# A smaller constant operand, a sooner start, and three constant products more within the embedding of a two-layer language-model tower

### What does this kernel compute?

```python
def reference(...):
    h = _L0_tok_ref(x, itok, itok, move_table, pp_table, W, b)       # embedding
    h = h + _L0_attn_ref(_layernorm(h), ...)                         # phase attention
    h = h + _L0_ffn_ref(_layernorm(h), ...)                          # 8 experts, top 2
    h = h + _L1_attn_ref(_layernorm(h), ...)                         # 4 layers of linear attention and FFN
    return h + _L1_ffn_ref(_layernorm(h), ...)                       # 8 experts, top 2

def _L0_tok_ref(tokens, pp_used, pp_max, move_table, pp_table, W, b):
    pp_ratio_token = floor(31.0 * (1.0 - minimum(pp_used / maximum(pp_max, 1), 1.0)))
    enc = relu(move_table[tokens])
    pp_enc = pp_table[pp_ratio_token]
    return einsum('btf,ef->bte', concatenate((enc, pp_enc), -1), W) + b
```

### Which lines change?

The tile of ones shrinks from 512 columns to 128, and the product reads it `blocks` times through a broadcast; the stationary operand is the same tile. Five of these products stand at the start in place of four. Three of 256 columns (`blocks=2`) are added: between the two products of the move table, within the pair of the third table, and between the two transposes of the embedding.

```diff
-    4, 3, 1, 1, 3, 9, 4, 3, 1)
+    5, 3, 1, 1, 3, 9, 4, 3, 1)          # WARM_START
...
-        warm = sb("warm", [P, 512], BF16)
+        warm = sb("warm", [P, P], BF16)
...
-            def keep_warm(n, where=junk_ps):
+            def keep_warm(n, where=junk_ps, blocks=4):
 
                 for _ in range(n):
-                    te.matmul(where, warm[:, 0:P], warm[:, :], start=True, stop=True)
+                    te.matmul(where[:, 0:blocks * P].rearrange("p (b c) -> p b c", c=P), warm[:, :],
+                              warm[:, :].unsqueeze(1).broadcast_to([P, blocks, P]), start=True, stop=True)
...
             te.matmul(tab_ps[0][:, :], moves[:, 0:P], move_w, start=True, stop=True).then_inc(tab_made, 1)
+            keep_warm(1, blocks=2)
             te.matmul(tab_ps[1][0:VOCAB2, :], moves[:, P:VOCAB], move_w, start=True, stop=True).then_inc(tab_made, 1)
...
             te.matmul(tab_ps[2][0:PPROWS, :], ppR[:, :], pp_w, start=True, stop=False)
+            keep_warm(1, blocks=2)
...
                 te.transpose(emb_ps(j), tile(HT, j), ident[:, :]).then_inc(emb_made[j], 1)
+                if j < NJ - 1:
+                    keep_warm(1, blocks=2)
```

### What does the profiler show before the change?

One profiled execution on the slowest core, in us unless ns is written; L12 is line 12 of the kernel. 1 busy time (PEld: TensorE's weight loads), 2 busy tenths in 40 slices (PEclk: granted clock), 3 DMA queues, 4 the chain that ended last, 5 costly groups with the idle time before them and its releaser, 6 DMA issues.

```text
span 128.5 us, 2293 instructions; the slowest of 8 cores (128.2 to 128.5 us)
## 1 busy us (share of the span) xinstructions
PE 118.3 (92%) x745; PEld 83.6 (65%) x752; DVE 85.0 (66%) x351; ACT 72.9 (57%) x155; POOL 34.0 (26%) x61
## 2 busy tenths in 40 slices
PE   5999999999999999987999899889997999999992
PEld 1573848557666766765877586658685768657751
DVE  6665696879871376878667866876697676451461
ACT  5412699658999924654545281548145515959610
POOL 7947301290039107212400422040404040000000
PEclk9999999999999999999999999999999999999999
DMA  4899999600000000000000000000000000000001
GB/s 68 180 323 273 306 295 359 218 19 0 0 8 0 0 0 0 3 0 5 0 0 0 0 0 5 0 0 0 3 0 5 0 0 0 0 0 3 5 0 41
DMA packets 2368, 6.80 MB, mean 53 GB/s; under 512 B 658, under 2 KB 1202, under 8 KB 1844
## 3 DMA queue, kind: packets, MB, share of 16 engines
q1 hardware_dynamic: 2210, 6.58, 17.2%
q10 hardware_dynamic: 146, 0.07, 0.2%
HBM read 6.52 MB, written 0.13 MB: 52 GB/s over the span
## 4 chain that ended last, share of the span: by engine, by line
PE 69%; DVE 18%; ACT 5%; issue 4%; POOL 1%; ACTq 0%; DVEq 0%
PE PS L1206 11%; PE PS L1218 9%; PE PS L1389 4%; PE PS L1081 4%; PE PS L1035 4%; DVE mom L721 4%; PE PS L1382 3%; PE PS L1054 2%; PE PS L1322 2%; PE PS L1345 2%; DVE Xn L756 2%; DVE var L735 2%; PE PS L1373 2%; PE PS L1193 2%; DVE Cen L736 2%
## 5 line engine op out<-in xcount | busy, mean ns | idle before, releaser
L448 POOL TENSOR_TENSOR rt<-var,power 128x2 f32<-128x2 f32 x28 | 19.1, 696 | 60.9 <-DVE var L735 44.0
L563 ACT ACTIVATE Hd<-PS,moev 128x512 f32<-128x512 f32 x32 | 19.9, 696 | 4.4 <-PE PS L1206 2.9
L1218 PE MATMUL PS<-Hd,w2m 128*64 128x256 f32 x128 | 16.2, 388 | 0.1
L907 DVE SCALAR_TENSOR_TENSOR Tmp<-PS,moev,Wb 128x256 f32<-128x256 f32 x12 | 5.8, 484 | 11.2 <-PE PS L1218 8.6
L1035 PE MATMUL PS<-warm 128*128 128x512 bf16 x33 | 11.1, 441 | 1.8 <-DVE warm L656 1.5
L1218 PEld LDWEIGHTS PS<-Hd,w2m 128*64 128x64 f32 x128 | 8.5, 136 | 5.7 <-ACT Hd L563 1.6
L721 DVE BATCH_NORM_STATS2 mom<-PS 128x6 f32<-128x128 f32 x24 | 7.1, 296 | 7.6 <-PE PS L1389 4.1
L1206 PE MATMUL PS<-SA,w1h 128*128 128x512 f32 x28 | 11.6, 416 | 0.0
L1206 PE MATMUL PS<-SA,w1l 128*128 128x512 f32 x28 | 11.0, 394 | 0.0
L494 ACT COPY XT<-PS 128x128 f32<-128x128 f32 x9 | 2.4, 266 | 11.3 <-PE PS L1081 11.3
L1081 PE MATMUL PS<-ident,Xn 128*128 128x128 f32 x20 | 6.5, 325 | 2.3 <-DVE Xn L756 1.9
(11 more groups left out here) (234 smaller groups left out, 266.5 us busy)
## 6 DMA issues: line engine op xcount, KB each, us to landing
w1r<-in_w1e SPq DMA_DIRECT2D x2, 1024.0 KB, 12.5
w2m<-in_w2e SPq DMA_DIRECT2D x2, 512.0 KB, 13.4
bd<-in_bd SPq DMA_DIRECT2D x1, 1024.0 KB, 12.1
f<-in_f SPq DMA_DIRECT2D x1, 1024.0 KB, 13.4
wa<-in_wa SPq DMA_DIRECT2D x1, 386.5 KB, 3.9
f<-in_f SPq DMA_DIRECT2D x1, 256.0 KB, 13.2
rows<-in_rows SPq DMA_DIRECT2D x1, 256.0 KB, 14.8
early<-in_early SPq DMA_DIRECT2D x1, 157.0 KB, 2.3
```

The costliest lines, as they stand in the source:

```text
L448: gp.tensor_tensor(rt[:, slot, c], var[:, slot, c], power[:, c], ALU.pow).then_inc(done[j], 1)
L563: ac.activation(Hd[:, i % HBUFS, c, :], up_bank(e, c), ACT.Gelu if m == 0 else ACT.Relu, bias=b1a[:, m, e, c:c + 1]).then_inc(up_read, 1)
L1218: ins = te.matmul(down_slot(e)[s * D:(s + 1) * D, :], w2m[m][:, e, c * D:(c + 1) * D], Hd[:, i % HBUFS, c, s * S:(s + 1) * S], start=(c == ...
```

### What were the times without the change?

| | |
|---|---|
| time, median of 3 runs | 130.38 us (130.33 to 130.53) |
| profiled execution: its own time, and its span | 130.26 us, 128.5 us |
| spans of the eight cores | 128.2 to 128.5 us |
| TensorE products busy | 118.3 us (92%), 745 instructions |
| TensorE weight loads | 83.6 us (65%) |
| VectorE, ScalarE, GpSimd | 85.0, 72.9, 34.0 us |
| chain of waits, by engine | TensorE 69%, VectorE 18%, ScalarE 5% |
| constant products (L1035) | 33, 11.1 us busy, 441 ns mean |

### What did the forecast say?

TensorE at 1.2 GHz was taken as the path in the first 12 us. Nearly nothing won at the start, +0.43 us for two products and about 0.1 for the third gave +0.5 us; forecast 130.8 us, range 129.3 to 131.1.

### Did it help?

Change in run time: +0.42%.

The change makes the kernel slower by 0.4%: 130.96 us (median of 8 runs, 130.79 to 131.26) against 130.38 us, ratio of the runs 1.0042 with a 95% interval of 1.0031 to 1.0054. That is +0.58 us. The profiled execution took 131.01 us; its cores span 128.7 to 129.3 us, where they spanned 128.2 to 128.5 us.

A forecast was written before the change was run, and what follows sets the result against it.

The forecast's parts named there:

- The three terms of its sum: First 12 us: two 256-column products in the chain at 0.21 us each, a third between the transposes about 0.1; sum +0.5 us.
- the sooner rise: TensorE's clock rising only a little sooner gives back part of the 0.5 us and ends within the noise.
- Nothing is won at the start: Products begin 0.35 us sooner, a fifth of 0.43 us fills that; token product still starts at 3.4 us, waiting for tok_f.
- The two products in the chain cost 0.21 us each: Two new 256-column products ahead of 1.91 us of embedding products, at 1.2 GHz 0.21 us each: +0.43 us.
- The third pushes the next transpose by 0.1 us: New product between the transposes, ahead of three constant products ending just before Xn is there, delays the next transpose about 0.1 us.
- The clock rises where it did: TensorE's clock rises where it did on the slowest core, after some ten microseconds of nearly unbroken work; condition for +0.5 us.
- The strongest counter-case: Denser start raises every core's clock by about 5 us; some 1.0 us gained, 129.4 us; faster by over 0.2% had 0.33.
- A sooner rise on some cores brings nothing: The slowest core counts, so a clock that rises sooner on only some cores gains nothing.

### Why the prediction came out right, and which of its terms did not

It forecast 130.8 us, slower by 0.4 us, within 129.3 to 131.1; the time was 130.96 us. Direction, size and the reason (a path made longer while the clock stayed low) held. The three terms of its sum (0.21, 0.21 and 0.1 us) did not: the first and third were too large, the second too small by more than half, and by luck they cancelled, 0.5 us forecast and 0.57 us in the trace (0.11, 0.46 and 0.00). The direction was favoured rather than sure: slower by over 0.2% had a chance of 0.47, and the 0.4 us forecast lies a little below the sum of 0.5, on the side of the sooner rise that did not come.

**The main cause.** One constant product of 256 columns, put between the two halves of the third embedding table's accumulation, makes the kernel slower; the rest of the change costs too little for the time to show. Put alone into the old kernel it gave 130.99 us against 130.50 (ratio 1.0043, 1.0029 to 1.0057); the change without it gave 130.56 (ratio 1.0002, 0.9993 to 1.0012). In the trace it lengthens the stretch from the pair's first half to the products behind from 0.56 to 1.03 us in the chain of waits (0.46 us by the starts on one core).

**"Nothing is won at the start": right.** The smaller fill took 0.18 us where 0.15 was estimated, the products began at 1.11 us instead of 1.51, and the token product still started at 3.4 us, since it waits for the token numbers that ScalarE converts: in both kernels it starts 0.14 us after that conversion on every core (3.24 and 3.38 us on core 5; 3.35 and 3.49 on core 1 before). The fifth constant product fills the 0.40 us gained. With the start alone the kernel took 130.47 us against 130.50.

**"The two products in the chain cost 0.21 us each": wrong, the term that failed.** It priced a product by its columns at 1.2 GHz and put the weight loads around it at nothing. The one between the two halves of the move table costs 0.11 us: all three products there use the whole array or nearly so (128*128, 128*128, 128*122), and the weight load of the last one, which stood partly uncovered before, now runs beneath the constant product (the load at 4.57 us, the constant product at 4.56, its own product at 4.78), so that 0.10 of the 0.21 us comes back. The one inside the third table's pair costs 0.46 us: the pair uses a 32x32 corner of the array, and going to the whole array and back uncovers two weight loads, 0.12 and 0.14 us in the chain of waits. With the product on the 32x32 corner, with the same 256 columns, it cost 0.21 us; just ahead of the pair, where one of the two changes of shape is there anyway, 0.33 us.

The Trainium skill, "TensorE: Matmul & The Clock Gate", section "The mechanism" of Part 3, says in its list of what overlaps that a weight load overlaps with products in flight only when their row groups differ; a few lines above it also lets a load run ahead when it goes to the background weight buffer. The traces do not agree with the list: a 32x32 load at 7.17 us ran beneath a product on the same 32 rows, and the 128x122 load at 4.57 beneath one on the same 128 rows. What stayed uncovered were loads for another part or size of the array.

**"The third pushes the next transpose by 0.1 us": wrong, it costs nothing.** The transpose of Xn behind it moved by 0.57 us, just what the first transpose of the embedding had moved; the three constant products that follow still ended at 12.18 us (10.69 + 1.49), ahead of the transpose at 12.27 us, which waits for Xn.

**"The clock rises where it did": right in what it was needed for.** The 16 embedding products took 1.98 us on all eight cores before and after. The rise came in both after them, between about 10.8 us and 13 us or later, differently on each core. The strongest counter-case, that the denser start raises the clock by 5 us on every core, did not come: with 5 constant products at the start it stayed low through the embedding. With 13 constant products in a row, eight more than in the change, the clock did rise on all eight cores before the token product. Estimated from the starts (0.42 us for one at the lower clock, 0.215 at the higher), that was at about 4.4 us on core 4 and 6.5 us on core 1. The embedding then took 4.49 us instead of 6.58 on core 4, which just paid for the delay; the 2.1 us are what the higher clock gave back there, less what TensorE waited there, 0.29 us for VectorE among it. That core was the best of the eight; with its slowest, whose clock fell back, the kernel took 132.12 us in its only run.

The Trainium skill, the same page, section "What's actually happening", says that the moment of the rise depends on where the first products fall in a count that runs freely, and puts the variation at ±500 ns. The runs agree that it varies from core to core with identical work, by more: about 4.4 to 6.5 us with the long start, in one run.

**"A sooner rise on some cores brings nothing": right.** In the change core 5, which rose last, started its first expert's products at 31.08 us, and core 4 at 30.75. Core 5 had the longest span, 129.3 us, while core 1, which rose first, had 128.9.

What stays open: what kind of work lets the clock rise. TensorE's records show it occupied almost without a break from 1.1 us in the change and from 1.5 us before, and the clock stayed low through the embedding. It rose within unbroken full-array bf16 products with the long start; in the change it rose within such products or behind them, on cores 5 and 6 only within the full-array f32 products from 13.2 us. Which property of the embedding's products kept it low wasn't tried. Why core 1 alone fell back with the long start is open too.

### What carries over to other kernels?

Price a product that is put between two others by what it does to their weight loads too: of 256 columns here, one between products on its own part of the array cost 0.11 to 0.21 us, one placed where the part changes anyway 0.33, one that adds a change there and back 0.46, and one ahead of a wait for data nothing. A filler that is meant to raise the clock should be checked by the length of the products behind it on every core, the last core to rise set the time here, and a sooner start of fillers gains nothing when the first real product waits for data.

### What did the runs show of the hardware that was not expected?

- A weight load ran beneath the product ahead when both used the same part of the array (32*32 after 32*32 at 7.17 us, 128*122 after 128*128 at 4.57 us), and stood uncovered after a change to another part (7.38 and 7.71 us in the change), 0.12 and 0.14 us. The kernel before shows the same at 5.76, 6.32, 6.95 and 7.51 us on core 4: each time the part changes, the load starts only with its own product.
- The granted clock of the profile reads 1.00 from the first stretch on, though products of 512 columns follow each other every 0.42 us there, the pace of 1.2 GHz, and every 0.215 us later. Before the first change of a core's clock the level has to be read from durations. A fall after that is shown: 0.50 from 10.5 to 12.5 us on core 1 with the long start.
- The clock can fall back some 3 us after it rose, though TensorE was occupied almost throughout: on that core it rose at about 6.5 us, at the end of 5.4 us of constant products, was granted 0.72 from 9.0 to 10.5 us, and the 16 products took 1.98 us, on core 4 1.10 us.
